# Self-attention core: the mask, the move to SBUF and the maximum in one VectorE operation, transposes one unit later

**Trace summary.** How to read it: one execution, slowest core, us unless ns; L and a number is a source line. 1 busy time by engine, 2 the same in 40 slices (tenths; PEclk the granted TensorE clock), 3 DMA queues, 4 the chain that set the end, 5 groups by cost and what they waited for, 6 DMA issues and landing times. The chain is left out here.

```text
span 3076.7 us, 47541 instructions
## 1 busy us (share of the span) xinstructions
PE 2767.7 (90%) x15658; PEld 1978.0 (64%) x15658; DVE 1461.4 (47%) x2628; ACT 1288.5 (42%) x2906; POOL 1108.3 (36%) x1023
## 2 busy tenths in 40 slices
PE   7987999996699598879999989999998879999997
PEld 3453443432588345568877879999997647777762
DVE  3475436775211307678874337776663441111115
ACT  2462524554111126556652228888882202222220
POOL 2352225664111205435553445555551011212116
PEclk9899999997699798999999999999999889999998
DMA  2342424310599413156666773444431119999986
GB/s 92 70 96 82 161 87 102 64 32 4 183 326 317 155 41 83 43 181 237 236 235 192 222 233 139 184 186 174 170 150 59 50 54 339 345 346 346 345 272 210
DMA packets 320543, 526.50 MB, mean 171 GB/s; under 512 B 35778, under 2 KB 169282, under 8 KB 312228
## 3 DMA queue, kind: packets, MB, share of 16 engines
q1 hardware_dynamic: 292004, 453.61, 45.2%
q0 software_dynamic: 13440, 44.05, 4.7%
q10 hardware_dynamic: 14976, 27.27, 2.4%
HBM read 369.52 MB, written 130.02 MB: 162 GB/s over the span
## 5 line engine op out<-in xcount | busy, mean ns | idle before, releaser
L1741 PE MATMUL ps<-moe_blocks_xgt,moe_blocks_w 128*128 128x128 f32 (+1 forms) x3072 | 362.8, 277 | 7.1 <-DMA moe_blocks_b1s<-rb_cols 4.3
L1741 PEld LDWEIGHTS ps<-moe_blocks_xgt,moe_blocks_w 128*128 128x128 f32 (+1 forms) x3072 | 350.4, 184 | 10.3 <-issue 10.1
L2670 POOL TENSOR_TENSOR normed<-normed,xa_core_rinv 128x257 f32<-128x257 f32 (+1 forms) x256 | 260.6, 1041 | 214.0 <-DVE xa_core_rinv L2594 214.0
L1812 DVE COPY moe_blocks_y<-ps 128x512 f32<-128x512 f32 x104 | 72.0, 692 | 454.3 <-PE ps L1723 454.3
L1723 PE MATMUL ps<-moe_blocks_w,moe_blocks_ht 128*128 128x512 f32 (+1 forms) x624 | 285.0, 593 | 0.0
L550 POOL TENSOR_TENSOR sa_w<-sa_w,sa_core_rinv 128x256 f32<-128x256 f32 (+3 forms) x128 | 159.4, 1254 | 236.5 <-DVE sa_core_rinv L497 236.5
L1689 POOL COPY moe_blocks_idx<-moe_index 128x1 uint32 (+1 forms) x104 | 19.2, 185 | 561.8 <-PE ps L1714 435.2
L2650 ACT ACTIVATE normed<-normed,xa_core_nmax,xa_rq 128x257 f32<-128x257 f32 (+1 forms) x256 | 206.8, 810 | 4.2
L2282 POOL TENSOR_TENSOR normed<-normed 128x512 f32<-128x512 f32 x96 | 150.5, 1568 | 116.9 <-DVE normed L2235 116.9
L1762 ACT ACTIVATE moe_blocks_xgt<-ps 128x512 f32<-128x512 f32 x104 | 62.1, 597 | 304.1 <-PE ps L1714 304.1
L787 DVE TENSOR_REDUCE xa_nmax<-ps 128x1 f32<-128x1024 f32 x128 | 149.2, 1217 | 58.6 <-PE ps L778 58.6
(11 more groups left out here) (333 smaller groups left out, 6525.3 us busy)
## 6 DMA issues: line engine op xcount, KB each, us to landing
moe_blocks_w<-L_ffn_rw SPq DMA_DIRECT2D x80, 704.0 KB
moe_blocks_w<-L_ffn_rw SPq DMA_DIRECT2D x80, 512.0 KB
moe_blocks_w<-L_ffn_w SPq DMA_DIRECT2D x24, 1408.0 KB
k_parts<-xa_parts SPq DMA_DIRECT2D x64, 512.0 KB, 3.3
v_parts<-xa_v_parts SPq DMA_DIRECT2D x128, 256.0 KB, 2.7
xa_parts<-k_parts SPq DMA_DIRECT2D x32, 1024.0 KB
xa_core_v<-v_parts SPq DMA_DIRECT2D x32, 1024.0 KB
moe_y<-moe_blocks_y ACTq DMA_DIRECT2D x104, 256.0 KB
```

The source lines that it names most:

```text
L1741: mm = nc.tensor.matmul(g.ps[0:fn, 2 + s % 2 + 2 * half, f * P:(f + 1) * P], w1s[s][:, k, half * F + f0:half * F + f0 + fn], xgt[:, s % 2, ...
L2670: ins = nc.gpsimd.tensor_tensor(prob[:, n % PR, lo:hi], prob[:, n % PR, lo:hi], rinv[:, n % PR, m:m + 1].to_broadcast([P, hi - lo]), ALU.mult)
```

**Starting point.**

| | before |
|---|---|
| median of 3 runs | 3082.03 us (3081.09 to 3088.36) |
| profiled execution, its own time | 3078.52 us |
| its span | 3076.7 us |
| mean granted PE clock | 0.943 |
| busy PE / DVE / ACT / POOL | 2767.7 / 1461.4 / 1288.5 / 1108.3 us |
| maximum (L493), x128 | first at 120.0, last at 1279.1 us; 412 to 1226 ns |
| exponentials (L527), x256 | 132.4 us busy, 524 ns mean |
| normalization (L550), x128 | 159.4 us busy, 1254 ns mean |
| transposes (L452), x640 | 122.9 us busy, 302 ns mean |

**Reference program.**

```python
scores = jnp.einsum('bhqd,bhkd->bhqk', q, k) / math.sqrt(dh)
causal = jnp.tril(jnp.ones((S, S), dtype=bool))
scores = jnp.where(causal, scores, jnp.finfo(jnp.float32).min)
probs = jax.nn.softmax(scores, axis=-1)
attn = jnp.einsum('bhqk,bhkd->bhqd', probs, v)
```

**Change tried.** DVE adds a row of zeros and mask (`border`, read from its right end so that the mask falls on the last 128 columns) to the scores, writes the negated sum to the ring in SBUF and takes the minimum in the same operation, one per head. The two mask products per unit are gone. ACT then works in place in SBUF with scale -1, and PE may refill a pair of score banks once DVE has read it, where it waited for the exponentials. The reciprocal comes one unit later in DVE's list, the transposes and their copies too (`SKEW` 4 for 3). The subtraction for the low parts goes from DVE to POOL. The wait for a free ring slot goes from ACT to DVE.

```diff
@@ -262,10 +262,10 @@
     def high(self, nc, i):
         nc.scalar.activation(self.parts[i % 2][:, 0:3:2, :], self.qk[:, :, i, :], ACT.Copy).then_inc(self.high_done, 1)
 
-    def low(self, nc, dve, i):
-        dve.wait_ge(self.high_done, i + 1)
-        nc.vector.tensor_tensor(self.parts[i % 2][:, 1:4:2, :], self.qk[:, :, i, :], self.parts[i % 2][:, 0:3:2, :],
-                                ALU.subtract).then_inc(self.low_done, 1)
+    def low(self, nc, ops, eng, i):
+        eng.wait_ge(self.high_done, i + 1)
+        ops.tensor_tensor(self.parts[i % 2][:, 1:4:2, :], self.qk[:, :, i, :], self.parts[i % 2][:, 0:3:2, :],
+                          ALU.subtract).then_inc(self.low_done, 1)
 
     def pack(self, sp, i):
         sp.wait_ge(self.low_done, i + 1)
@@ -381,8 +381,8 @@
                 dve.wait_ge(cos_done, j + 1)
                 nc.vector.tensor_tensor(dst[:, b * KC + c, :], rc[:, j % 2, :], rs[:, j % 2, :],
                                         ALU.add).then_inc(rotated, 1)
-            heads.low(nc, dve, 0)
-            heads.low(nc, dve, 1)
+            heads.low(nc, nc.vector, dve, 0)
+            heads.low(nc, nc.vector, dve, 1)
 
 
 def self_core(nc, g, st, heads, v, ot, masks, spare):
@@ -390,14 +390,14 @@
 
     NI, QB, U = B * KC, S // P, 2 * (S // P)
     N = NI * U
-    SKEW, LAG, PR = 3, 2, 6
+    SKEW, LAG, PR = 4, 2, 6
     SCORE, TURN, VALUE = (0, 2), (4, 5, 6), 7
     prob = spare[:, :, :].rearrange("p k (a n) -> p (k a) n", n=S)
     pt = g.xt[:, :, :].rearrange("p k (a n) -> p (k a) n", n=S)
-    mask16 = st.sbuf("mask16", [P, P], BF16)
+    border = st.sbuf("border", [P, S])
     nmax, rsum = st.sbuf("nmax", [P, PR, 2]), st.sbuf("rsum", [P, PR, 2])
     rinv = st.sbuf("rinv", [P, PR, 2, 1])
-    mask_done = st.sem("mask_done")
+    border_done = st.sem("border_done")
     scores, max_done, exp_done = st.sem("scores"), st.sem("max_done"), st.sem("exp_done")
     rinv_done, prob_done = st.sem("rinv_done"), st.sem("prob_done")
     turned_dve, turned_act = st.sem("turned_dve"), st.sem("turned_act")
@@ -424,14 +424,11 @@
                 if u % U == 0:
                     heads.wait_packed(pe, i)
                 if u >= 2:
-                    pe.wait_ge(exp_done, 2 * (u - 1))
+                    pe.wait_ge(max_done, u - 1)
                 t = heads.packed[i % 2]
                 for h in range(2):
-                    nc.tensor.matmul(g.ps[:, bank + h, 0:n], t[:, 2 * p + h, 0, qb * P:n], t[:, 2 * p + h, 1, 0:n],
-                                     start=True, stop=False)
-                for h in range(2):
-                    mm = nc.tensor.matmul(g.ps[:, bank + h, qb * P:n], g.ident16[:, :], mask16[:, :], start=False,
-                                          stop=True)
+                    mm = nc.tensor.matmul(g.ps[:, bank + h, 0:n], t[:, 2 * p + h, 0, qb * P:n], t[:, 2 * p + h, 1, 0:n],
+                                          start=True, stop=True)
                 mm.then_inc(scores, 1)
 
             def turn(u):
@@ -471,7 +468,6 @@
                                               pt[:, at + h, j * P:(j + 1) * P], start=(j == 0), stop=(j == qb))
                 mm.then_inc(pv_done, 1)
 
-            pe.wait_ge(mask_done, 1)
             for u in range(N + SKEW):
                 if u < N:
                     score(u)
@@ -484,17 +480,25 @@
 
         @block.vector
         def _(dve):
-            nc.vector.tensor_copy(mask16[:, :], masks[:, :]).then_inc(mask_done, 1)
+            nc.vector.memset(border[:, 0:S - P], 0.0).then_inc(border_done, 1)
+            nc.vector.tensor_copy(border[:, S - P:S], masks[:, :]).then_inc(border_done, 1)
+            dve.wait_ge(border_done, 2)
             for u in range(N + SKEW):
                 if u < N:
                     i, qb, p, n = place(u)
                     bank = SCORE[u % 2]
                     dve.wait_ge(scores, u + 1)
-                    nc.vector.tensor_reduce(nmax[:, u % PR, :], g.ps[:, bank:bank + 2, 0:n], X_AXIS, ALU.max,
-                                            negate=True).then_inc(max_done, 1)
-                if 1 <= u <= N:
-                    dve.wait_ge(exp_done, 2 * u)
-                    nc.vector.reciprocal(rinv[:, (u - 1) % PR, :, 0], rsum[:, (u - 1) % PR, :]).then_inc(rinv_done, 1)
+                    if u >= PR:
+                        dve.wait_ge(turned_dve, u - PR + 1)
+                        dve.wait_ge(turned_act, (u - PR + 1) // 2)
+                    for h in range(2):
+                        ins = nc.vector.tensor_tensor_reduce(prob[:, 2 * (u % PR) + h, 0:n], g.ps[:, bank + h, 0:n],
+                                                             border[:, S - n:S], -1.0, 3.4e38, ALU.add, ALU.min,
+                                                             nmax[:, u % PR, h:h + 1])
+                    ins.then_inc(max_done, 1)
+                if 2 <= u <= N + 1:
+                    dve.wait_ge(exp_done, 2 * (u - 1))
+                    nc.vector.reciprocal(rinv[:, (u - 2) % PR, :, 0], rsum[:, (u - 2) % PR, :]).then_inc(rinv_done, 1)
                 if u >= SKEW:
                     i, qb, p, n = place(u - SKEW)
                     tile = QB * i + qb
@@ -506,8 +510,6 @@
                         nc.vector.tensor_copy(pt[:, at:at + 2, 0:n], g.ps[:, TURN[0]:TURN[0] + 2, 0:n]).then_inc(pt_dve, 1)
                     else:
                         nc.vector.tensor_copy(pt[:, at, 0:n], g.ps[:, TURN[2], 0:n]).then_inc(pt_dve, 1)
-                if u < N and u % U == 4 and u // U + 2 < NI:
-                    heads.low(nc, dve, u // U + 2)
 
         @block.scalar
         def _(act):
@@ -520,12 +522,10 @@
                     i, qb, p, n = place(u)
                     s = u % PR
                     act.wait_ge(max_done, u + 1)
-                    if u >= PR:
-                        act.wait_ge(turned_dve, u - PR + 1)
-                        act.wait_ge(turned_act, (u - PR + 1) // 2)
                     for h in range(2):
-                        nc.scalar.activation(prob[:, 2 * s + h, 0:n], g.ps[:, SCORE[u % 2] + h, 0:n], ACT.Exp,
-                                             bias=nmax[:, s, h:h + 1], accum_out=rsum[:, s, h:h + 1]).then_inc(exp_done, 1)
+                        nc.scalar.activation(prob[:, 2 * s + h, 0:n], prob[:, 2 * s + h, 0:n], ACT.Exp,
+                                             bias=nmax[:, s, h:h + 1], scale=-1.0,
+                                             accum_out=rsum[:, s, h:h + 1]).then_inc(exp_done, 1)
                 if u < N and u % U == 3 and u // U + 2 < NI:
                     heads.wait_packed(act, u // U)
                     heads.high(nc, u // U + 2)
@@ -549,6 +549,8 @@
                 pool.wait_ge(rinv_done, u + 1)
                 nc.gpsimd.tensor_tensor(prob[:, 2 * s:2 * s + 2, 0:n], prob[:, 2 * s:2 * s + 2, 0:n],
                                         rinv[:, s, :, 0:1].to_broadcast([P, 2, n]), ALU.mult).then_inc(prob_done, 1)
+                if u % U == 4 and u // U + 2 < NI:
+                    heads.low(nc, nc.gpsimd, pool, u // U + 2)
 
 
 def cross_core(nc, g, st, packs, v, ot):
```

**Effect.** The kernel now needs 0.74% more time.

The changed kernel took 3104.17 us (median of 4 runs, 3102.50 to 3117.84) against 3083.82 us (median of 4) for the kernel before, measured beside it: ratio 1.0074, 95% interval 1.0042 to 1.0106. It is slower by 0.7%, some 20 us. The profiled execution of the changed kernel is the slowest of its four (3117.84 us, span 3116.1 us), so its trace shows about 14 us more than the median does.

A forecast was written before the change was run, and what follows sets the result against it. A ring of waits among scores, maximum and exponentials, not a full engine, bounds self-attention. From 2.06 to 1.87 us per unit, 0.19 x 128 = 24 us less, a microsecond or so lost in fill and drain: 3058 us, range 3030 to 3088.

The forecast's parts named there:

- a longer fill and drain: Start and end of the self-attention cores: the change loses a microsecond or so there, against 24 us gained.
- The ring of waits: Self-attention: scores wait for exponentials of two units ago, maximum for mask product, exponentials for maximum; ACT waits 40.9 us in 130.
- 1.87 us per unit: Forecast time of one two-head unit in the self-attention cores, for 2.06 us before; the engines alone allow about 1.7.
- the second ring: The transpose banks in self-attention, which wait for DVE and ACT; said to keep some of the idle time.
- counter-case: Self-attention: ACT's exponentials from SBUF and POOL's subtraction delay the transposes; unit grows to 2.2 us, 3100 us; slower: 0.12.
- the dearer exponentials: ACT in self-attention reads SBUF instead of PSUM: up to 0.13 us more per exponential, 1.5 to 1.75 per unit.
- an engine that is not full: DVE in self-attention, busy 1.65 us of each 2.06 us unit; the subtraction leaving it was put at about 0.15.

**Why the prediction was wrong.**

The prediction was 3058 us with a range of 3030 to 3088, and a gain of 24 us; the kernel became slower, 3104.17 us against 3083.82.

Words used here: a self-attention core runs once in each of the two layers, in eight groups of eight units; the steady groups are the middle six of each core, twelve in all. The end of a core is from the last group's first exponential to the output projection. "At full clock" is a mean granted clock of 1.00.

**The main cause.** The transposes and their copies come four units behind the scores for three. With only this undone (and the reciprocal with it) the changed kernel took 3074.23 us, 30 us less; with only the transposes and copies moved, the kernel before took 3099.06 us against 3086.49 us. The prediction had it as "a microsecond or so lost in a longer fill and drain". That is the step that failed. The ends alone measured 9.8 us longer, and the steady groups became longer too. The prediction took the later unit for slack, but every engine works its list in order, and in each iteration the score, maximum and exponential of one unit now meet the transposes and copies of another one. The Trainium skill has the rule in "PSUM — Partial Sum Buffer", section "Engine vs sequencer instructions": the queues of ScalarE, VectorE and GpSimd are strictly first in, first out. The trace agrees, with a copy of 512 columns that starts only as the 1.04 us high part ahead of it ends.

The runs show three ways in which the later unit costs:

- The order. At full clock a group takes 17.3 us with the transposes later and 16.3 us without in the kernel with the plain maximum; with the change's other parts it takes 16.5 us (one group) and 15.8 us. In the kernel with the plain maximum PE waits in such a group 0.84, 0.84 and 1.46 us for ACT's copies, where it waited once for 0.66 us; the longest is for a copy that now stands behind exponentials which wait for a maximum behind DVE's subtraction. The changed kernel has the subtraction on POOL and so lacks that one. It has another, 1.13 us for a copy behind ACT's high part; with the high part an iteration later that wait was 0.18 us, but the group still 16.6 us. There the order costs as a whole, and no single meeting has been shown to.
- The clock. In eleven of twelve steady groups of the changed kernel the granted clock has a mean of 0.77 to 0.86; in one of them PE is busy for 0.78 us of 2 us and then runs at 0.50 for about 7 us. With the unit undone its least busy 2 us hold 1.06 us in a group that keeps its clock, and six of the twelve are at 1.00. (In the kernel before 1.15 of 2 us was followed by a fall, so this figure alone does not tell which groups fall.) In the changed kernel a group at 1.00 took 16.5 us and one at 0.80 took 19.2 us. "TensorE: Matmul & The Clock Gate" of the Trainium skill, section "HAM oscillation — how this bites in real kernels", describes such swings between full and half rate in a kernel whose TensorE waits for a transfer in every tile of its loop. The traces agree as to the two levels and to waits before a fall; here TensorE waits for other engines.
- The end. It takes 27.2 and 27.1 us in the two layers, 22.3 and 22.2 us with the unit undone, and part of that end runs at half clock.

The traces with the unit later and with it undone differ by 36.4 us in the cores (302.3 and 265.9 us). The ends are 9.8 us of it and the twelve steady groups 29.4 us (224.4 and 195.0 us); the first groups are 2.8 us shorter with the change. If the order costs 0.7 us in each of the twelve, 8.4 us, the clock has the other 21 us. That split is an estimate, since no run held the clock; that the later unit is the cause is measured.

Two things stay open. The later unit cost 30 us in the changed kernel but 12.6 us in the kernel before, where the ends are 11.2 us longer and the steady groups only 7.7 us: why the clock falls in so many more groups of the changed kernel is not shown. And the reciprocal moved only in the first of these two comparisons, so it may have a part in the difference, though PE's weight loads wait less for POOL with it later (4.3 against 9.0 us in 130 us).

**The ring of waits.** The prediction held that scores waiting for exponentials and the maximum for the mask products bound the stretch, and that taking them out would save 0.19 us per unit. This failed too. The waits that it priced were real: ACT waited 40.9 us for the maximum and DVE 24.9 us for the last product of the scores in 130 us. But the link that the change takes out, scores that wait for exponentials, was only 4.8 us of PE's weight loads and 1.9 us of its products. DVE waits for the score products themselves once the mask products are gone, 28.7 us in the changed kernel. With the fused operation, without the mask products, and with the old order and the subtraction on POOL, a group takes 15.8 us at full clock; with the old maximum, the mask products and the subtraction on POOL it takes 15.9 (the prediction's 1.87 us per unit would be 15.0). Between these two ACT's wait for the maximum and DVE's for the scores fell by 4.9 and 8.8 us in 130 us, and the transposes' waits for ACT's copy rose by 7: the second ring, which the prediction named as its strongest counter-case, was there all along. It did not make the unit longer by itself, as was feared; it kept the gain. That the counter-case had 3100 us, near the 3104.17 measured, is luck: its own causes, the dearer exponentials and POOL's subtraction, were both in the kernel that took 3074.23 us.

**The subtraction.** It was counted as 0.15 us of DVE's time per unit, and with that as relief of an engine that is not full. It took 1.50 us per eight units, 0.19 us each, and it was the only part of the change that gained. On POOL alone it made the kernel before faster by 0.5% (3070.26 against 3084.48 us): a group at full clock went from 16.3 to 15.9 us, and where eight of twelve groups had a fall of the clock and took 17.1 to 17.3 us, none had one any more. The subtraction stood in DVE's list ahead of a maximum for which ACT and PE wait: around it PE was busy for 2.23 of 4 us before a fall, and for 2.99 of 4 us once it was on POOL. On POOL it takes 2.36 us. The Trainium skill's "GPSIMD Engine Reference", section "Engine selection", has GpSimd about two times slower than VectorE for additions and products of tiles; here it was 2.36 against 1.50 us, 1.6 times, and 1.9 times the 1.23 us that the same subtraction took on VectorE ahead of the cores. The prediction's fear that it would delay the normalizations came true in part: the weight loads of the transposes waited 8.3 us for POOL in 130 us, 1.5 us before. It cost less than the move gained: with the subtraction back on DVE the changed kernel took 3120.34 us, 16 us more.

**What held.** The fused operation took 0.69 us for 512 columns, forecast 0.68. The exponential from SBUF was dearer by 0.03 us for 256 columns, not by up to 0.13. With the mask products put back in addition, the changed kernel took 3108.87 us, within its spread, so their absence is not the cause of the loss.

In medians: some 14 us gained by the subtraction on POOL, nothing clear, at most a few us lost, by the fused form and the missing products, and 30 us lost by the later unit on top of them, so some 20 us in all. These are differences of kernels in this order; as the 12.6 us show, the parts do not simply add.

**What to carry to other kernels.**

When a wait between engines is taken out, look for the next ring of the same length before pricing the gain: here 4.9 and 8.8 us of waits went from two engines and 7 us came back at another bank. And price the very link that the change removes, here 4.8 us of the weight loads' time, not the waits beside it. A deeper skew is not free slack: it changes which work stands ahead of which in every in-order list, lengthens the drain, and was dearer here (30 us) than all the rest of the change was worth (10 us). Price a pause of TensorE also by the clock that it may lose, and try the parts of a change one at a time.

**What was not expected of the hardware.**

The granted clock made small pauses dear. In one execution a group with a clock of 1.00 took 16.5 us and its neighbour, at 0.82, 19.2 us, for the same work. A later unit that is 0.7 us dearer per group at full clock thus became 2.4 us dearer on average (29.4 us over twelve groups). And it can go from one pattern to the other within a layer: with the mask products kept, layer 0 ran groups of 16.9 and 17.2 us at 1.00 and, three groups later, 19.5 us at 0.83.
